# Attention with unpadded queries and keys, transposes read where the tokens lie, delayed sums, and last product groups of 48 and 32 tokens

**Trace summary.** The page is one execution under the profiler, slowest core; times in us unless marked ns, Lnnn a source line. Parts: engine busy times, 40 slices in busy tenths (PEclk is TensorE's granted clock), DMA queues, the critical chain, the costliest instruction groups (busy, mean ns, idle before and its releaser), DMA issues. The chain is left out here.

```text
span 1531.1 us, 51281 instructions
## 1 busy us (share of the span) xinstructions
PE 1369.3 (89%) x20779; PEld 855.1 (56%) x20779; DVE 872.5 (57%) x2978; ACT 858.1 (56%) x1489; POOL 607.6 (40%) x311
## 2 busy tenths in 40 slices
PE   2899989989999999989999999999874587799995
PEld 1677755545555555545554555555643366566674
DVE  6555836555555555545555565565217645676764
ACT  4444436667777777757676777777222123444532
POOL 3000025667676666756666676667320000000000
PEclk9999989999999999999999999999975697799997
DMA  4757343444444434444443444443150100112100
GB/s 110 220 146 183 105 108 87 104 110 111 112 114 110 115 101 115 111 101 105 111 110 101 114 110 115 111 109 86 43 154 3 29 4 2 32 32 62 31 0 16
DMA packets 63483, 139.53 MB, mean 91 GB/s; under 512 B 13532, under 2 KB 20723, under 8 KB 63237
## 3 DMA queue, kind: packets, MB, share of 16 engines
q1 hardware_dynamic: 62132, 133.13, 33.4%
q10 hardware_dynamic: 1136, 3.31, 0.7%
HBM read 75.44 MB, written 10.48 MB: 56 GB/s over the span
## 5 line engine op out<-in xcount | busy, mean ns | idle before, releaser
L421 PE MATMUL bank<-imgs,r_h 64*64 64x450 f16 (+2 forms) x7056 | 408.7, 374 | 14.6 <-issue 9.9
L583 ACT ACTIVATE g<-bank,gn 128x256 f32<-128x256 f32 x392 | 198.6, 566 | 226.5 <-DVE gn L808 226.5
L872 POOL TENSOR_TENSOR vv<-vv,expo 128x8 f32<-128x8 f32 x101 | 165.4, 1637 | 389.5 <-DVE vv L795 389.5
L421 PEld LDWEIGHTS bank<-imgs,r_h 64*64 64x64 f16 x7056 | 192.3, 107 | 186.2 <-issue 62.6
L593 ACT ACTIVATE g2r<-bank,gn 128x256 f32<-128x256 f32 x392 | 250.1, 813 | 21.9 <-DMA g2s<-g2r 21.5
L878 POOL TENSOR_TENSOR imgs<-g,imgs 128x1024 f16<-128x1024 f32 x98 | 209.4, 2136 | 83.5 <-DVE gn L808 83.5
L884 POOL TENSOR_TENSOR mid<-g2s,mid 128x1024 f16<-128x1024 f32 x98 | 209.9, 2142 | 7.6 <-ACT mid L608 6.0
L438 PE MATMUL bank<-big,mid 128*64 128x384 f16 x1536 | 199.7, 328 | 6.6 <-POOL mid L884 3.9
L768 DVE BATCH_NORM_STATS2 stat<-bank 128x6 f32<-128x256 f32 x392 | 139.6, 419 | 110.0 <-PE bank L421 110.0
L421 PE MATMUL bank<-imgs,r_l 64*64 64x480 f16 (+2 forms) x3528 | 201.0, 369 | 0.0
L442 PE MATMUL bank<-big,mid 128*64 128x192 f16 x1536 | 189.9, 247 | 0.0
(11 more groups left out here) (185 smaller groups left out, 1715.3 us busy)
## 6 DMA issues: line engine op xcount, KB each, us to landing
g2s<-g2r SPq DMA_DIRECT2D x392, 128.0 KB, 2.4
im<-x_dram SPq DMA_DIRECT2D x294, 134.7 KB
g<-in_proj SPq DMA_DIRECT2D x48, 256.0 KB, 4.2
w<-in_w SPq DMA_DIRECT2D x16, 576.0 KB, 5.1
z_dram<-g2s SPq DMA_DIRECT2D x96, 54.0 KB
mid<-z_dram SPq DMA_DIRECT2D x6, 864.0 KB, 10.8
x_dram<-big ACTq DMA_DIRECT2D x2, 1488.4 KB, 10.3
big<-in_x SPq DMA_DIRECT2D x3, 784.0 KB, 8.0
```

Source lines behind the costliest of these rows:

```text
L421: mm = pe.matmul(o[:, :, lo:hi, xl:xh], w[CH * r:CH * r + CH, t, :], img(s, part)[CH * r:CH * r + CH, 2 * h:2 * h + 2, lo + dy - 1:hi + dy ...
L583: op = act.activation(g1[s][:, k, :], c1p[s][k // 2][:, (k % 2) * PIX:(k % 2) * PIX + PIX], ACT.Gelu, bias=gn[s][:, 1, 0, k:k + 1], scale= ...
L872: pool.tensor_tensor(vv[:, 2], vv[:, 1], expo[:, 0:2 * QN].rearrange("p (l n) -> p l n", l=2), ALU.pow)\
```

**Old kernel.**

| what | value |
|---|---|
| median of 3 runs | 1536.04 us (1534.41 to 1542.12) |
| the profiled execution's own time | 1532.92 us |
| its span, first to last instruction | 1531.1 us |
| TensorE matmuls busy | 1369.3 us (89%) |
| VectorE busy | 872.5 us (57%) |
| ScalarE busy | 858.1 us (56%) |
| mean granted TensorE clock | 0.944 of full speed |

**Reference program.**

```python
x = _conv2d(x, conv1_w, conv1_b)           # 16x16 patches, 64 channels
...                                        # group norms, gelus, two more 3x3 convolutions
x = _conv2d(x, proj_w, proj_b, stride=P, pad=0)      # 64*256 -> 192 per token
embeddings = x.reshape(bsz, seq_len, E) + row_emb[row_pos][None] + col_emb[col_pos][None]
# attention 1: softmax over the queries
scores = jnp.einsum('bhqe,bhke->bhqk', q, k) * scale
probs = jax.nn.softmax(scores, axis=2)
ctx = jnp.einsum('bhqk,bhke->bhqe', probs, v)
# attention 2, then the experts: softmax over the keys
attn = jax.nn.softmax(jnp.einsum('bhqd,bhkd->bhqk', q, k) * scale, axis=-1)
o = jnp.einsum('bhqk,bhkd->bqhd', attn, v).reshape(Bx, Nx, C)
```

**Patch.** Queries and keys are projected as 384 unpadded columns in all, three 128-row outputs for both; two heads share 32 rows, and each key is stored twice, with the other head's rows multiplied by zero. The first transposes read the tokenizer's result in place, weights are loaded before the token copies, and transposes and projections rotate over four banks. VectorE takes a pair's sums after the next pair's subtraction, with three buffers for the probabilities. The last product groups hold 48 and 32 tokens and have banks of their own; the group before them ends inside the steps.

```diff
-NHG = -(-TOK // HG)
+NHG = 13
+OCT0 = [min(GO * G, OCTS - 4) for G in range(NHG)] + [OCTS]
+NTOK = [(OCT0[G + 1] - OCT0[G]) * NBAT for G in range(NHG)]
...
+FULL, HALFS = [0, 1, 4, 5, 8, 9, 10, 11], [2, 3, 6, 7]
+NJ = [4, 4, 2, 2]
...
-                    pe.wait_ge(p_l2, G * GO + GO)
-                    need(pe, p_take, G * 4)
+                    pe.wait_ge(p_l2, OCT0[G + 1] if isinstance(G, int) else G * GO + GO)
+                    if bank is accp:
+                        need(pe, p_take, G * 4)
+                    else:
+                        pe.wait_ge(p_g1, 2 * OCTS)
...
             def last_product():
-                nt = TOK - (NHG - 1) * HG
+                nt = NTOK[NHG - 1]
                 pe.wait_ge(p_l2, OCTS)
-                pe.wait_ge(p_take, (NHG - 1) * 4)
...
+                if u >= 95:
+                    pairs = list(range(32, 48) if u == 95 else range(48, 64) if u == 96 else ())
...
-            product(NHG - 3, 0, list(range(HALF // 2 - GO, HALF // 2)))
-            product(NHG - 2, 1, list(range(HALF // 2)))
+            product(NHG - 2, 1, list(range(HALF // 2)), PS[0])
             last_product()
...
-            for dst, src in PIECES[0::2]:
-                sp.dma_start(dst, src).then_inc(t_in, 16)
             for L in range(2):
                 for dst, src in ATTN[L]:
                     sp.dma_start(dst, src).then_inc(t_attn[L], 16)
                 if L == 0:
+                    for dst, src in PIECES[0::2]:
+                        sp.dma_start(dst, src).then_inc(t_in, 16)
...
+                    if n == 0:
+                        nt = HELD[g + 1] - HELD[g]
+                        for c in range(2):
+                            mm = pe.transpose(PS[4 + k % 4][0:EK, c * 128:c * 128 + nt], res[0:nt, g, c * EK:c * EK + EK],
+                                              ident[0:nt, 0:nt])
+                        mm.then_inc(t_tr, 1)
+                        continue
...
-                for m in range(2):
-                    for j in range(NCH):
-                        for h in range(2):
+                for h in range(2):
+                    for b in range(3):
+                        if n >= 4:
+                            pe.wait_ge(t_qkc, L * 6 + n - 3)
+                        for c in range(2):
+                            mm = pe.matmul(PS[4 + n % 4][:, 0:HT], wqk[L][:, c, 128 * b:128 * b + 128],
+                                           x_T2[:, c, h * HT:h * HT + HT], start=(c == 0), stop=(c == 1))
...
+                for n in range(NPAIR + 2 + L):
                     if n < NPAIR:
+                        scores(L, n)
                     if L == 0:
+                        if n >= 2:
+                            context0(n - 2)
                     else:
+                        if 2 <= n < NPAIR + 2:
+                            turn(n - 2)
+                        if n >= 3:
+                            context1(n - 3)
...
+                            for par in range(2):
+                                cp = act.activation(k_T2[o, (b // 2) * 2 + par, t], bank[p, 0:HT], ACT.Identity,
+                                                    bias=bqk[L][p, 2 + b // 2 * 2 + par:3 + b // 2 * 2 + par],
+                                                    scale=par_mask[p, par:par + 1])
...
                     ins.then_inc(t_sub, 1)
-                    dve.wait_ge(t_exp, k + 1)
-                    link(dve.tensor_reduce(sm[:, :], p[:, :, :], AX_X, ALU.add))
...
+                    if n:
+                        finish(n - 1)
+                finish(NPAIR - 1)
```

More of the change, by code:

```diff
@@ L210, in slots, with group @@
                 step(0, u)
+        def group(u):
+            return divmod(u, GO) if u < OCT0[NHG - 1] else (NHG - 1, u - OCT0[NHG - 1])
         def shifted(c, t, o):
@@ L426, in conv2, with product @@
                     mm.then_inc(p_conv, 1)
-            def product(G, s, pairs):
+            def product(G, s, pairs, bank=accp):
                 if pairs[0] == 0:
@@ L437, in product @@
                         q, at = 2 * i + h, slice(CH * h, CH * h + HG)
-                        pe.matmul(accp[at, 0:2 * E], g2_h[s][:, q, :], wc[:, q, :, :], start=(i == 0),
+                        pe.matmul(bank[at, 0:2 * E], g2_h[s][:, q, :], wc[:, q, :, :], start=(i == 0),
                                   stop=(i == HALF // 2 - 1), skip_group_check=True)
@@ L441, in product @@
                         q, at = 2 * i + h, slice(CH * h, CH * h + HG)
-                        mm = pe.matmul(accp[at, 0:E], g2_l[s][:, q, :], wc[:, q, 0, :], start=False,
+                        mm = pe.matmul(bank[at, 0:E], g2_l[s][:, q, :], wc[:, q, 0, :], start=False,
                                        stop=(i == HALF // 2 - 1), skip_group_check=True)
@@ L475, in pe_step @@
                     conv1(n + AHEAD, (u + AHEAD) % 2, 1, 0)
-                if ahead >= 0:
+                if not pairs:
+                    pass
+                elif ahead >= 0:
                     product(i * 2 + ahead, ahead % 2, pairs[:-1])
@@ L622, in act_step @@
                 if u >= 2:
-                    high2(n - 2, u % 2, (u - 2) // GO % 2, NBAT * ((u - 2) % GO), i * 2 + (u - 2) // GO)
+                    G, at = group(u - 2)
+                    high2(n - 2, u % 2, G % 2, NBAT * at, i * 2 + G)
             act_step(0, -2)
@@ L808, in coefs, with take @@
                 dve.tensor_tensor(gn[k][:, 1], beta[:, :, :], vv[:, 4], ALU.subtract).then_inc(p_gn, 1)
-            def take(G, g, s):
-                rg = res[CH * s:CH * s + HG, g if isinstance(g, int) else bass.ds(g, 1), :]
+            def take(G, g, s, bank=accp, nt=HG):
+                rg = res[CH * s:CH * s + nt, g if isinstance(g, int) else bass.ds(g, 1), :]
                 if not isinstance(g, int):
@@ L818, in take @@
                         dve.wait_ge(p_take, G * 4 + n)
-                    dve.scalar_tensor_tensor(rg, accp[CH * h:CH * h + HG, m * E:m * E + E], 1.0 / (S * S), rg,
+                    dve.scalar_tensor_tensor(rg, bank[CH * h:CH * h + nt, m * E:m * E + E], 1.0 / (S * S), rg,
                                              ALU.mult, ALU.add).then_inc(p_take, 1)
             def last_take():
-                nt = TOK - (NHG - 1) * HG
+                nt = NTOK[NHG - 1]
                 dve.wait_ge(p_acc, NHG)
@@ L854, in _ @@
             take(NHG - 3, NG - 2, 0)
-            take(NHG - 2, NG - 2, 1)
+            take(NHG - 2, NG - 2, 1, PS[0], NTOK[NHG - 2])
             last_take()
@@ L896, in pool_step @@
                 if u >= 3:
-                    low2(n - 3, (u - 3) % 2, (u - 3) // GO % 2, NBAT * ((u - 3) % GO))
+                    G, at = group(u - 3)
+                    low2(n - 3, (u - 3) % 2, G % 2, NBAT * at)
             for u in range(-2, 0):
@@ L924, in tower @@
         x_T2 = x_T[:, 0:2 * TOK].rearrange("p (k t) -> p k t", t=TOK)
-        qk_T = [sb("q_T", [128, NCH * TOK + 64]), sb("k_T", [128, NCH * TOK + 64])]
+        qk_T = [sb("q_T", [128, 2 * TOK + 64]), sb("k_T", [128, 4 * TOK + 64])]
+        q_T2 = qk_T[0][:, 0:2 * TOK].rearrange("p (c t) -> p c t", t=TOK)
+        k_T2 = qk_T[1][:, 0:4 * TOK].rearrange("p (c t) -> p c t", t=TOK)
+        par_mask = sb("par_mask", [128, 2])
         ctx_T = sb("ctx_T", [128, NCH, TOK])
@@ L930, in tower @@
         vn = sb("vn", [128, HEADS, HPAD])
-        prob = [sb(f"prob{i}", [128, HEADS, SEQ]) for i in range(2)]
+        prob = [sb(f"prob{i}", [128, HEADS, SEQ]) for i in range(3)]
         prob_T = [sb(f"prob_T{i}", [SEQ, HEADS, 128]) for i in range(2)]
         mx, sm, ri = sb("mx", [128, HEADS]), sb("sm", [128, HEADS]), sb("ri", [128, HEADS])
-        wqk = [[sb(f"w{n}{L}", [EK, 2, 128 * NCH]) for n in "qk"] for L in range(2)]
+        wqk = [sb(f"wqk{L}", [EK, 2, 2 * E]) for L in range(2)]
         wv = [sb(f"wv{L}", [EK, 2, E]) for L in range(2)]
         wo = [sb(f"wo{L}", [128, NCH, E]) for L in range(2)]
-        bqk = [sb(f"bqk{L}", [128, 2 * NCH]) for L in range(2)]
+        bqk = [sb(f"bqk{L}", [128, 6]) for L in range(2)]
         rows = sb("rows", [128, 8, E])
@@ L977, in tower @@
         block = ctx.enter_context(nc.Block())
-        cuts = sorted(set(range(0, TOK, GT)) | set(range(0, TOK, 128))) + [TOK]
-        PIECES = [(h_tok[t % GT:t % GT + e - t, t // GT, :], res[t % 128:t % 128 + e - t, t // 128, :])
-                  for t, e in zip(cuts, cuts[1:])]
+        cuts = sorted(set(range(0, TOK, GT)) | set(range(0, LAST0, 128)) | {LAST0}) + [TOK]
+        held = [(t // 128, t % 128) if t < LAST0 else (NG - 1, t - LAST0) for t in cuts]
+        HELD = [128 * g for g in range(NG - 1)] + [LAST0, TOK]
+        PIECES = [(h_tok[t % GT:t % GT + e - t, t // GT, :], res[p:p + e - t, g, :])
+                  for t, e, (g, p) in zip(cuts, cuts[1:], held)]
         CONST = [(rows[:], a["rows"]), (wg[:], a["wg"]), (b2[:], a["b2"]), (iota[:], a["iota"])]
-        ATTN = [[(wqk[L][0][:], a[f"wq{L}"]), (wqk[L][1][:], a[f"wk{L}"]), (wv[L][:], a[f"wv{L}"]),
```

(194 more changed lines are left out.)

21 lines of the change are left out of this document (10 added, 11 removed).

**After the run.** The kernel now needs 2.4% less time.

The changed kernel took 1497.87 us (median of 4 runs, 1490.23 to 1503.31) beside 1535.22 us for the kernel before: a ratio of 0.9757, with a 95% interval of 0.9726 to 0.9787. A second set of 4 runs, made later beside one of the experiments, gave 1496.14 us, a ratio of 0.9745 (0.9694 to 0.9796). The profiled execution's span is 1495.9 us, against 1531.1 us.

The account below looks back on a forecast made before the run. Between about 1080 and 1320 us no engine is full; a chain of products, loads, projections and softmax steps sets the end. Savings of 16, 5.6, 3.5, 4, 5 and 3 us sum to 37 us, so 1499 us, range 1488 to 1514 us.

Parts of the forecast that it names:

- half of the query and key projections: Query and key projections of both layers: half of the matmuls go, the later, cheaper half counted as saved, about 16 us.
- The key evictions: In the query and key projections: the doubled key evictions fall to ScalarE, which idles there.
- The tail of the tokenizer: At the tokenizer's end: TensorE's waits of 3.9 us for GpSimd and 1.7 us for VectorE both go, 5.6 us.
- Products moved into the steps: In the tokenizer: the products moved into the steps neither gain nor lose.
- The start of the tower: First projection starts when the last weight lands; with the seven token copies behind the weights, about 3.5 us saved.
- Transposes over four banks: Two later rounds of transposes: the 0.36 us evictions between them overlap, about 2 us a round, 4 us.
- The pairs: Eight pairs a layer: 0.70 us of exponentials leave VectorE's chain; some 5 us in the first layer, 3 us net in the second.
- The second layer: Second layer's pairs: TensorE nearly full, the last two pairs' transposes queue, costing about 2 us; 3 us net gain.
- the way to a slower kernel: Second layer: TensorE's fixed order puts transposes and evictions into each pair's chain, 1542 us; chance of slower 0.02.

**Why the prediction was right.**

The forecast was 1499 us, 37 us less than before; the medians differ by 37.35 us. Six terms made it up, each a piece of work or a wait that leaves the chain which sets the end. The mechanisms held, but the terms did not all come out as sized.

- **The main cause: half of the query and key projections.** This was the largest term, counted as 16 us because the clock is low when each projection starts and only the later, cheaper half of the matmuls was taken as saved. The projections went from 19.38 and 18.61 us to 10.25 and 10.06 us, which is 17.7 us, nearly half of the whole gain. TensorE is busy through them without a gap. That they stand on the chain was shown by doing them four times in the changed kernel: 47.95 us more in the two projections, 48.6 us more in the median. The saving was 1.7 us above the forecast. The granted clock shows why. Its mean in the two projections was 0.83 and 0.86 before and 0.79 and 0.81 after; time by clock is 16.1 and 16.0 us before, 8.1 us in each after. So half of the work went, 16 us at full clock, as forecast. But the clock was also at its lower level (0.50) for 6.7 and 5.2 us at the start of the projections before, and for 4.2 and 3.9 us after: 3.8 us less, worth some 1.9 us by an estimate from these clocks. The forecast took that start as unchanged.
- **The key evictions.** They doubled and were said to be free, since ScalarE idles there. So it was: with every matmul of the projections done twice and four times between the same evictions, they grew to 18 to 19 and to 34 us, in step with TensorE's work.
- **The tail of the tokenizer.** Two waits, 3.9 us for GpSimd's low parts (what is left of each number without its half-precision high part) and 1.7 us for a free bank, were to go: 5.6 us. The tail gained 6.7 us, but not by these two alone. The 3.9 us went. Of the 1.7 us only 0.4 us did: the step that failed is that the last group would not wait, for it now waits 1.3 us for GpSimd instead. What the forecast lacked is the clock: after the idle 3.9 us it was granted 0.51 from 1086.1 to 1089.5 us before the change and 1.00 throughout after it, which by an estimate from these clocks is worth 1.7 us. Together that is 6.0 us; the other 0.7 us are not assigned. With groups of 64 and 16 tokens put back alone, TensorE stood idle for 8.0 us waiting for GpSimd and the tail was 8.2 us longer, so a bank of its own is worth nothing unless the sizes change too.
- **Products moved into the steps.** The prediction said that they neither gain nor lose. They made the last steps longer: from the last low part of the images to the start of the last convolution matmul 9.0 us became 12.3 us. The same work left the stretch behind it, and there TensorE now works from 1080 to 1090 us without a gap (10.00 us busy at a granted clock of 1.00, where it was 6.07 us at 0.83).
- **The start of the tower.** Weights ahead of the token copies on the DMA queue were to bring 3.5 us. The stretch from the tokenizer's last addition to the first projection fell from 10.64 to 6.63 us, and with the copies put in front again it was 10.3 us.
- **Transposes over four banks.** Counted at 4 us for two rounds, they brought about 2 us: from the end of the normalised tokens' scaling to the second projection 4.87 us became 3.83 us, and from the end of GpSimd's power in the last layer norm to the first matmul of the experts 14.30 us became 13.20 us. The step that failed is that the 0.36 us evictions would overlap. TensorE no longer waits for them, but in the first of these rounds seven evictions stood on the chain one after another, at the pace of the seven VectorE additions (0.35 us each) that feed the transposes. Two of the seven, from the chain of the changed kernel:

```profile
1190.65 0.62 PE bank L1049 x2
...
1191.30 0.35 ACT x_T L1234
1191.67 0.35 ACT x_T L1234
```

- **The pairs.** Exponentials of 0.70 us were to leave VectorE's chain, for 5 us in the first layer and 3 us net in the second. One pair now follows the next after 3.40 us instead of 4.25 us, and the first layer's stretch gained 5.7 us. But its output projection, the same work, took 9.50 us instead of 8.47 us, which gave 1.0 us back: the granted clock in it was 0.74 instead of 0.83, and time by clock is 7.0 us in both. With the sums taken at once again the first layer's pairs took 8.5 us more. That is above the gain, because the rest of the change costs time without that order: 4.64 us a pair, with the next pair's scores (1.17 us) and a context product (0.88 us) ahead of the scaling on the chain.
- **The second layer, and the way to a slower kernel.** The prediction feared that the transposes and their evictions would enter each pair's chain. They did, in the first pairs only, and the layer gained 1.8 us instead of 3 us. Its two parts: from the first pair's maxima to the last pair's it took 27.85 us, against 31.31 us, a gain of 3.5 us where 5 us were counted; from the last pair's maxima to the output projection 12.38 us, against 10.81 us, so the queue of transposes at the end cost 1.6 us where 2 us were counted. What failed is the gain of the pairs. Chain of waits of the changed kernel in the second layer (L1086 are the transposes, L1268 their evictions, L1096 the context, L1066 the scores):

```profile
1223.10 2.81 PE bank L1086 x12
...
1225.93 1.57 ACT prob_T L1268 x3
...
1227.63 2.77 PE bank L1086 x12
1230.40 1.14 PE bank L1096 x48
1231.54 1.10 PE bank L1066 x48
1232.64 2.72 PE bank L1086 x12
...
1248.35 1.50 PE bank L1086 x12
```

From 1218 to 1236 us the granted clock is 0.53, nearly all at the lower level (1.2 GHz), and TensorE's own order, transposes, context, scores, is the chain. From 1236 to 1256 us it is 1.00 (2.4 GHz), the same 12 transposes take 1.50 us, and VectorE leads again at about 3.6 us a pair. Before the clock fell TensorE was busy 3.44 of 6 us (1212 to 1218 us); before it rose, 6.00 of 6 us (1230 to 1236 us). The Trainium skill, page "TensorE: Matmul & The Clock Gate", section "Part 1: The HAM clock gate", gives the same two levels, 1.2 and 2.4 GHz; the 2.81 and 1.50 us of the same transposes, a ratio of 1.87, come near that factor of 2. What the layer would have gained at the higher clock from its start was not tried.

Cut at the same instructions, the two profiles differ by 35.2 us; 2.07 us of variation ahead of the change hide a part, so the change itself gives 37.3 us there. The 37 us forecast were met so closely by luck in part, since errors cancelled: the projections, the tail and the start gave some 3 us more than counted, transposes and second layer some 3 us less. Three of these differences, 1.9 us in the projections, 1.7 us in the tail and 1.0 us lost in the first output projection, come from the granted clock and not from work or waits.

**What to carry to other kernels.**

Cut both traces at the starts of the same few instructions and add up the stretches: a sum of small terms can then be checked term by term, where medians with a spread of several us can't. When a doubled cost gives a smaller difference than its rows, raise the dose before doubting the rows. Multiply the time of a stretch in which TensorE has no gap by its mean granted clock: if the product is the same in two kernels, the work is, and the difference is the clock's. And when a stage is given more buffers, look for the engine that empties them: the chain moves there, as it did to the seven evictions of the transposes.

**What was not expected of the hardware.**

The granted clock in the last experts differed between kernels whose instructions there are the same: 0.95 and 0.93 over 20 and 10 us in the changed kernel, 1.00 with the projections done twice, and the part from the layer norm after the second attention to the end took 226.2 and 224.0 us. With the projections done four times it took 223.8 us. What decides it was not tried. The first layer's output projection, unchanged, took 8.47 us before the change and 8.89 to 9.64 us in the kernels after it. There the clock accounts for it: granted 0.83 before and 0.73 to 0.79 after, and time by clock is 7.0 to 7.1 us in every one. It was at the lower level when this projection started, and rose after 2.8 us before the change and after 4.9 us in the changed kernel.
